# A fused decoder layer on eight cores: mask rows made on ScalarE, and weight rounding moved between periods of the attention loop

## The chip, the cores and the metric

The kernel runs on the 8 cores of one Trainium2 chip. Two cores share one sequence of the batch of four, and each does one half (256) of its 512 tokens. No core talks to another. The metric is the device time of the slowest core in microseconds. Five engines matter in the text: TensorE (PE; its weight loads are shown apart as PEld), VectorE (DVE), ScalarE (ACT), GpSimd (POOL) and SyncE (SP), which issues the DMAs.

## What is computed

The reference is a post-norm decoder layer in float32: latent attention with 16 heads, cross attention to a context of 64 rows, and a mixture of experts, each followed by a residual sum and a layer norm. The change touches the first part and the preparation of the second within it.

```python
q = rms_norm(x @ wq_a, q_a_norm_w) @ wq_b          # 16 heads of 128, half of each rotated (rope)
c, k_pe = split(x @ wkv_a)                          # latent of 128, shared rotated keys of 64
kv = rms_norm(c, kv_a_norm_w) @ wkv_b               # k_nope 64 and v 128 for each head
attn = softmax(qs @ ks.T * SCALE); out = attn @ v
x = layernorm(x + concat_heads(out) @ wo)
...
k = _ln(y @ Wk + bk, kn_w, kn_b)                    # cross attention: 16 heads of 32, k normed per head
x = layernorm(x + xattn(x, ctx)); x = layernorm(x + ffn(x))
```

## The kernel before

Every product is made of three: each operand is split into a high part of reduced precision (`_hi`, fp32r) and the rest (`_lo`), and hi*hi, hi*lo and lo*hi are summed. So each tile that goes into a product is first rounded (mostly by ScalarE, a Copy into the `_hi` tile) and then has its rest made by a subtraction (VectorE for what comes from PSUM, GpSimd for weights and for the rotated queries).

Each engine has its own program, written out by hand in `attention_phase`, and they meet by semaphores alone. After a prologue (the latents, the first pair's queries and keys) each engine runs a loop over `period(n)`, n = 0 to 15, one for each head. In period n TensorE turns the two halves of head n's probabilities (`turn`, L460) with the scores of head n + 1 between them (`scores`, L445), adds head n - 2 to the output (`output`, L496), makes the values of head n - 1 (`values`, L485), projects the queries (even n, `q_project`, L415) or the keys (odd n, `k_project`, L426) of a later pair of heads, and weighs the latents by the turned probabilities (`weigh`, L474). VectorE finds the maxima (`neg_max`, L871), normalises (`inv` L876, `probs` L880) and makes the rests `pT_lo` (L885), `ol_lo`, `o_lo` and `k_lo`. ScalarE copies the turned probabilities (`pT_hi`, L715), takes the exponentials (L708, two a period, one for each half of the core's tokens), and rounds values, latents, queries and keys.

Heads go in pairs j = 0 to 7. A pair's query and key weights are 640 columns (`wqk_raw`, rounded into `wqk_hi` by `split_qk`, L704, rest `wqk_lo` on GpSimd, L1034), and its value and output weights are 1280 columns in two parts of 640 (`wvo_raw`, `wvo_hi` by `split_vo`, L697, `wvo_lo` on GpSimd, L1045). Both are double-buffered: SP issues the load of pair j when GpSimd has made the rest of pair j - 2. The order of all this within a period is that of the code: for ScalarE in its `period` (L732 on), for GpSimd in its loop over n. In period 1 ScalarE rounds the query/key weights of pair 4 last, in period 2 both parts of pair 1's V/O weights between the two exponentials. From pair 2 on the first part of a pair's V/O weights is rounded at the end of an odd period and the second in the middle of the next even one. In period 2 GpSimd waits for the rounded queries (`q_hi`), makes `q_lo`, then the two parts of `wvo_lo` of pair 1, then `wqk_lo` of pair 4.

`make_small` on VectorE, at the end of period 2, makes two small things that are used only once after the last period: the masked bias rows `mask_b` (four strips of 16 columns of `head_mask`, each times the key norm's bias, one scalar per partition) and `row_head` (a sum over 16 columns of the identity). `project_bias` on TensorE multiplies `mask_b` with the context's keys, and VectorE multiplies its result with `row_head`.

```python
            def make_small():
                ...
                dve.tensor_scalar(mask_b[:, :, 0:XH], head_mask[:, :, 0:XH], ln_wb[:, 1, 0:1], None, ALU.mult)\
```

The cross attention and the experts follow behind a barrier of all engines of the core (the end of the block), and are not touched.

Of the kernel before, what the change touches and what calls it, by code (L numbers as in the profile page):

```python
# [8 lines left out]
ACT = mybir.ActivationFunctionType  # L9
ALU = mybir.AluOpType  # L10
# [19 lines left out]
PAIRS = H // 2  # L30
QK_W = 2 * DK + 2 * DK + 2 * NOPE
VO_W = 2 * VD + 2 * D


XH, HD = 16, 32
# [72 lines left out]
def attention_phase(nc, kept, dram):  # L108
# [8 lines left out]
    with ExitStack() as ctx:  # L117
# [89 lines left out]
            "ident_made", "padded", "rows_kept", "small_made", "ctx_kept", "xwkv_loaded", "xwq_loaded", "kv_done", "kv_kept", "kv_parts",  # L207
            "k_copied", "q0_turned0", "q0_turned1", "q0_hi", "q0_lo0", "q0_lo1", "k_scaled", "turned_k",
            "xwq_hi_kept", "xwq_lo_kept")}
# [139 lines left out]
        def _(pe):  # L349
# [182 lines left out]
            def project_bias():  # L532

                pe.wait_ge(s["kv_parts"], 2)
                pe.wait_ge(s["small_made"], 4)
                for d in range(DT):
                    mm = pe.matmul(TR[1][:, d * KEYS:(d + 1) * KEYS], mask_b[:, d, :], kT[:, d, :], start=True,
                                   stop=True)
                mm.then_inc(s["turned_k"], 1)
# [59 lines left out]
        def _(act):  # L599
# [111 lines left out]
            def keep_turned(n, t):  # L711
                act.wait_ge(s["turned"], QT * n + t + 1)
                if n:
                    act.wait_ge(s["ol_done"], n)
                act.activation(pT_hi[:, :, t * P:(t + 1) * P], TR[t][:, :].rearrange("p (k q) -> p k q", k=TT),  # L715
                               ACT.Copy).then_inc(s["pT_hi_kept"], 1)
# [14 lines left out]
            def period(n):  # L731
                j = n // 2 + 2  # L732
                keep_turned(n, 0)
                if n == 0:
                    split_vo(0, 0)
                    split_vo(0, 1)
                    keep_k(1)
                keep_turned(n, 1)
                if n + 1 < H:
                    softmax(n + 1, 0)  # L740
# [6 lines left out]
                if n == 1:  # L747
                    split_qk(3)
                if n == 2:
                    split_vo(1, 0)  # L750
                if n % 2 == 0 and 0 < j - 2 < PAIRS - 1:
# [9 lines left out]
                keep_latent(n)  # L761
                if n % 2 == 1 and j + 2 < PAIRS:
                    split_qk(j + 2)
                if n > 1 and n % 2 == 1 and j - 1 < PAIRS:
                    split_vo(j - 1, 0)
# [64 lines left out]
        def _(dve):  # L830
# [66 lines left out]
            def period(n):  # L897
# [16 lines left out]
                split_latent(n)  # L914
                if n == 2:
                    make_small()
                if n == KEYS_PERIOD - 1:
# [15 lines left out]

            def make_small():

                dve.wait_ge(s["context_loaded"], 64)
                dve.wait_ge(s["padded"], 3)
                dve.tensor_scalar(mask_b[:, :, 0:XH], head_mask[:, :, 0:XH], ln_wb[:, 1, 0:1], None, ALU.mult)\
                   .then_inc(s["small_made"], 1)

                dve.wait_ge(s["ident_made"], 2)
                dve.tensor_reduce(row_head[:, :], ident[:, 0:XH].rearrange("p (d h) -> p h d", d=DT), AX.X, ALU.add)\
                   .then_inc(s["small_made"], 1)
# [55 lines left out]
            dve.wait_ge(s["turned_k"], 2)  # L999
            dve.wait_ge(s["small_made"], 5)  # L1000
            cube = [P, DT, P // HD, KEYS]
# [29 lines left out]
        def _(pool):  # L1031
# [66 lines left out]
            for n in range(H):  # L1098
# [7 lines left out]
                if n and n % 2 == 0 and j + 1 < PAIRS:  # L1106
                    if j > 1:
                        split_vo(j, slice(0, VO_W // 2))
                    take_rest_of_q(pool, j + 1)
                    if j == 1:  # L1110
                        split_vo(j, slice(0, VO_W // 2))
                    split_vo(j, slice(VO_W // 2, VO_W))
                    if j + 3 < PAIRS:
                        split_qk(j + 3)
# [1061 lines left out]
```

## Time and profile before

| | |
|---|---|
| median of 3 runs | 251.49 us (251.23 to 251.86) |
| the profiled execution's own time | 251.74 us |
| its span, first to last instruction, slowest core (6) | 249.9 us |
| spans of the eight cores | 248.5 to 249.9 us |
| busy in the span: PE, DVE, ACT, POOL | 235.0, 194.6, 157.4, 168.2 us |
| the attention loop's periods 0 to 15 on TensorE | 33.4 to about 134 us |
| granted TensorE clock, mean of the core | 0.999 |

The profiled execution took 1.8 us more than its span; that part lies before the first and after the last instruction. Times in the timelines below count from the start of the span. A bracket behind a row is the time for which the engine stood idle ahead of it, and the instruction that ended it.

### The profile page before, as it was taken

What the parts mean: (1) busy time and instruction counts of PE and PEld (TensorE: products, weight loads), DVE (VectorE), ACT (ScalarE), POOL (GpSimd) and SP (SyncE); (2) the same over time, 40 slices, a digit from 0 to 9 for tenths busy, and PEclk for the clock granted to TensorE, in tenths of its full rate; (3) what the DMA queues carried; (4) which work ended last, traced back from release to release, by engine and by line L of the source; (5) the groups of instructions that cost most, each with busy time, mean ns of one, the idle gap of its engine ahead of it and who ended that gap; (6) DMA issues with size and microseconds to landing.
All of it is one profiled execution on the core that took longest, in us unless ns stands there. A gap on an engine that the chain in (4) does not pass through costs nothing. (4 is left out here: it accounts for less than half of the span.)

```text
span 249.9 us, 4452 instructions; the slowest of 8 cores (248.5 to 249.9 us)
## 1 busy us (share of the span) xinstructions
PE 235.0 (94%) x1508; PEld 206.0 (82%) x1508; DVE 194.6 (78%) x385; ACT 157.4 (63%) x329; POOL 168.2 (67%) x164
## 2 busy tenths in 40 slices
PE   7899799999999999999999999989899998999991
PEld 7798568888889888987888599668699997999990
DVE  4367888989898989898994666976538999995734
ACT  2177887887788888887775445557667364344432
POOL 5366888979897979887598377734217965976220
PEclk9999999999999999999999999999999999999999
DMA  7789437656240404040001357300452653552002
GB/s 147 226 229 282 162 84 172 171 176 182 77 143 34 127 0 130 0 126 4 0 1 29 142 179 210 129 0 7 164 199 85 205 217 94 161 159 97 1 0 84
DMA packets 11091, 28.95 MB, mean 116 GB/s; under 512 B 2582, under 2 KB 4758, under 8 KB 10044
## 3 DMA queue, kind: packets, MB, share of 16 engines
q1 hardware_dynamic: 11068, 28.66, 38.6%
q8 instruction: 12, 0.20, 0.4%
q14 instruction: 11, 0.09, 0.1%
HBM read 26.69 MB, written 0.52 MB: 109 GB/s over the span
## 5 line engine op out<-in xcount | busy, mean ns | idle before, releaser
L1624 POOL TENSOR_TENSOR gu_lo<-gu_raw,gu_hi 128x512 fp32r<-128x512 f32 (+1 forms) x24 | 31.7, 1347 | 9.0 <-ACT gu_hi L1613 7.7
L708 ACT ACTIVATE X<-X,neg_max 128x512 f32<-128x512 f32 x32 | 21.1, 660 | 12.9 <-DVE neg_max L871 12.7
L1045 POOL TENSOR_TENSOR wvo_lo<-wvo_raw,wvo_hi 128x640 fp32r<-128x640 f32 (+2 forms) x16 | 25.0, 1570 | 2.6 <-ACT wvo_hi L697 2.6
L880 DVE TENSOR_SCALAR probs<-X,inv 128x512 f32<-128x512 f32 x32 | 24.0, 751 | 1.1
L885 DVE TENSOR_TENSOR pT_lo<-TR,pT_hi 128x512 fp32r<-128x512 f32 x32 | 21.9, 684 | 1.8 <-ACT pT_hi L715 1.7
L2018 POOL TENSOR_TENSOR fh_lo<-h,fh_hi 128x256 fp32r<-128x256 f32 x12 | 10.3, 862 | 18.7 <-DVE fh_hi L1897 18.7
L871 DVE TENSOR_REDUCE neg_max<-X 128x1 f32<-128x512 f32 x32 | 21.8, 680 | 0.3 <-PE X L445 0.3
L1746 PE MATMUL GU<-xT_hi,gu_hi 128*128 128x256 f32 x84 | 21.1, 283 | 0.0
L1746 PE MATMUL GU<-xT_hi,gu_lo 128*128 128x256 f32 x84 | 21.0, 282 | 0.0
L460 PE MATMUL TR<-ident,probs 128*128 128x128 f32 x128 | 19.6, 275 | 1.4 <-DVE probs L880 0.7
L715 ACT ACTIVATE pT_hi<-TR 128x512 fp32r<-128x512 f32 x32 | 18.2, 600 | 2.8 <-PE TR L460 2.7
L460 PEld LDWEIGHTS TR<-ident,probs 128*128 128x128 f32 x128 | 14.7, 141 | 6.0 <-DVE probs L880 3.3
L474 PE MATMUL M<-pT_hi,c_hi 128*128 128x256 f32 x64 | 18.2, 284 | 0.2 <-DVE pT_lo L885 0.2
L474 PE MATMUL M<-pT_hi,c_lo 128*128 128x256 f32 x64 | 18.1, 283 | 0.0
L474 PE MATMUL M<-pT_lo,c_hi 128*128 128x256 f32 x64 | 18.1, 282 | 0.0
L1746 PEld LDWEIGHTS GU<-xT_hi,gu_hi 128*128 128x128 f32 x84 | 16.0, 191 | 0.3
L1746 PEld LDWEIGHTS GU<-xT_hi,gu_lo 128*128 128x128 f32 x84 | 16.0, 191 | 0.3
L445 PE MATMUL X<-k_hi,q_hi 128*128 128x512 f32 x32 | 15.2, 475 | 0.9 <-DVE q_lo L262 0.9
L1034 POOL TENSOR_TENSOR wqk_lo<-wqk_raw,wqk_hi 128x640 fp32r<-128x640 f32 x8 | 12.5, 1575 | 3.6 <-ACT wqk_hi L704 3.6
L241 POOL TENSOR_TENSOR q_lo<-q_rot,q_hi 128x512 fp32r<-128x512 f32 x7 | 9.1, 1293 | 8.6 <-ACT q_hi L673 8.6
L1841 ACT ACTIVATE silu<-GU,bias 128x256 f32<-128x256 f32 x12 | 5.7, 474 | 13.4 <-PE GU L1746 11.6
L1643 DVE TENSOR_TENSOR dn_lo<-dn_raw,dn_hi 128x1024 fp32r<-128x1024 f32 x8 | 13.2, 1646 | 0.6 <-ACT dn_hi L1638 0.4
(408 smaller groups left out, 835.7 us busy)
## 6 DMA issues: line engine op xcount, KB each, us to landing
gu_raw<-in_wgu_dram SPq DMA_DIRECT2D x6, 1024.0 KB, 6.1
wvo_raw<-in_wvo_dram SPq DMA_DIRECT2D x8, 640.0 KB, 6.0
dn_raw<-in_wdn_dram SPq DMA_DIRECT2D x6, 512.0 KB, 6.3
wqk_raw<-in_wqk_dram SPq DMA_DIRECT2D x8, 320.0 KB, 6.6
stage<-in_x_dram SPq DMA_DIRECT2D x2, 512.0 KB, 10.3
stage<-in_xwkv_dram SPq DMA_DIRECT2D x1, 1024.0 KB, 7.6
stage<-in_xwq_dram SPq DMA_DIRECT2D x4, 256.0 KB, 5.3
xwv<-in_xwkv_dram SPq DMA_DIRECT2D x2, 512.0 KB, 7.5
```

The costliest lines, as they stand in the source:

```text
L445: mm = pe.matmul(S[t][:, :], lhsT, rhs, start=i == 0, stop=i == 2)
L460: mm = pe.transpose(TR[t][:, k * P:(k + 1) * P], probs[:, t, k * P:(k + 1) * P], ident[:, :])
L474: mm = pe.matmul(latent, lhsT, rhs, start=k == 0 and i == 0, stop=k == TT - 1 and i == 2)
L708: act.activation(S[t][:, :], S[t][:, :], ACT.Exp, bias=neg_max[:, n % 2, t:t + 1], scale=1.0, accum_out=total[:, n % 2, t:t + 1]).then_inc ...
L715: act.activation(pT_hi[:, :, t * P:(t + 1) * P], TR[t][:, :].rearrange("p (k q) -> p k q", k=TT), ACT.Copy).then_inc(s["pT_hi_kept"], 1)
L871: dve.tensor_reduce(neg_max[:, n % 2, t:t + 1], S[t][:, :], AX.X, ALU.max, negate=True)\
L880: dve.tensor_scalar(probs[:, t, :], S[t][:, :], inv[:, n % 2, t:t + 1], None, ALU.mult)\
L885: dve.tensor_tensor(pT_lo[:, :, t * P:(t + 1) * P], TR[t][:, :].rearrange("p (k q) -> p k q", k=TT), f32(pT_hi[:, :, t * P:(t + 1) * P]), ...
L1045: pool.tensor_tensor(wvo_lo[:, j % 2, cols], wvo_raw[:, j % 2, cols], f32(wvo_hi[:, j % 2, cols]), ALU.subtract).then_inc(s["wvo_lo_kept"], 1)
L1624: op = pool.tensor_tensor(gu_lo[:, k % 2, d, 0:width(k)], gu_raw[:, k % 2, d, 0:width(k)], f32(gu_hi[:, k % 2, d, 0:width(k)]), ALU.subtract)
L1643: dve.tensor_tensor(dn_lo[:, k % 2, :, :], dn_raw[:, k % 2, :, :], f32(dn_hi[:, k % 2, :, :]), ALU.subtract).then_inc(s["dn_lo"], 1)
L1746: mm = pe.matmul(GU[k % 2 * HT + a][:, u * NQ:(u + 1) * NQ], lhsT, rhs, start=i == 0, stop=i == len(steps) - 1)
```

## The change

Four edits. ScalarE rounds the first V/O part of pair 1 at the end of period 1, as for the other pairs, and no longer in period 2; GpSimd splits it ahead of `q_lo` in period 2, as for the other pairs. ScalarE rounds the query/key weights of pairs 4 to 7 behind the second copy of turned probabilities of periods 2, 4, 6 and 8, and no longer at the end of periods 1, 3, 5 and 7. ScalarE makes `mask_b` at the end of period 13 (an ACTIVATE with a scale per partition), with a semaphore of its own, `mask_made`, for which `project_bias` waits. VectorE keeps the sum `row_head`, now at the end of period 12.

```diff
...
@@ -532,7 +532,7 @@
             def project_bias():
 
                 pe.wait_ge(s["kv_parts"], 2)
-                pe.wait_ge(s["small_made"], 4)
+                pe.wait_ge(s["mask_made"], 1)
                 for d in range(DT):
                     mm = pe.matmul(TR[1][:, d * KEYS:(d + 1) * KEYS], mask_b[:, d, :], kT[:, d, :], start=True,
                                    stop=True)
@@ -736,6 +736,8 @@
                     split_vo(0, 1)
                     keep_k(1)
                 keep_turned(n, 1)
+                if n and n % 2 == 0 and j + 1 < PAIRS:
+                    split_qk(j + 1)
                 if n + 1 < H:
                     softmax(n + 1, 0)
                 if n == 0:
@@ -746,8 +748,6 @@
                     split_q(j - 1)
                 if n == 1:
                     split_qk(3)
-                if n == 2:
-                    split_vo(1, 0)
                 if n % 2 == 0 and 0 < j - 2 < PAIRS - 1:
                     split_vo(j - 2, 1)
                 if n + 1 < H:
@@ -759,9 +759,12 @@
                 if n % 2 == 1 and j < PAIRS:
                     keep_k(j)
                 keep_latent(n)
-                if n % 2 == 1 and j + 2 < PAIRS:
-                    split_qk(j + 2)
-                if n > 1 and n % 2 == 1 and j - 1 < PAIRS:
+                if n == 13:
+                    act.wait_ge(s["context_loaded"], 64)
+                    act.wait_ge(s["padded"], 3)
+                    act.activation(mask_b[:, :, 0:XH], head_mask[:, :, 0:XH], ACT.Copy, scale=ln_wb[:, 1, 0:1])\
+                       .then_inc(s["mask_made"], 1)
+                if n % 2 == 1 and j - 1 < PAIRS:
                     split_vo(j - 1, 0)
                 if n == KEYS_PERIOD:
                     act.wait_ge(s["centred"], 3 + 3 * DT + 3)
@@ -912,8 +915,8 @@
                 if n % 2 == 1 and n // 2 + 2 < PAIRS:
                     split_k(n // 2 + 2)
                 split_latent(n)
-                if n == 2:
-                    make_small()
+                if n == 12:
+                    sum_mask()
                 if n == KEYS_PERIOD - 1:
                     dve.wait_ge(s["kv_kept"], 1)
                     dve.wait_ge(s["centred"], 3 + 3 * DT)
@@ -931,13 +934,7 @@
             def sum_heads(heads, means, done):
                 dve.tensor_reduce(means, heads, AX.X, ALU.add).then_inc(done, 1)
 
-            def make_small():
-
-                dve.wait_ge(s["context_loaded"], 64)
-                dve.wait_ge(s["padded"], 3)
-                dve.tensor_scalar(mask_b[:, :, 0:XH], head_mask[:, :, 0:XH], ln_wb[:, 1, 0:1], None, ALU.mult)\
-                   .then_inc(s["small_made"], 1)
-
+            def sum_mask():
                 dve.wait_ge(s["ident_made"], 2)
                 dve.tensor_reduce(row_head[:, :], ident[:, 0:XH].rearrange("p (d h) -> p h d", d=DT), AX.X, ALU.add)\
                    .then_inc(s["small_made"], 1)
@@ -997,7 +994,7 @@
             split_values(H - 1)
 
             dve.wait_ge(s["turned_k"], 2)
-            dve.wait_ge(s["small_made"], 5)
+            dve.wait_ge(s["small_made"], 4)
             cube = [P, DT, P // HD, KEYS]
             dve.tensor_tensor(bk[:, :, :, :],
                               TR[1][:, 0:DT * KEYS].rearrange("h (d k) -> h d k", k=KEYS).unsqueeze(2).to_broadcast(cube),
@@ -1104,11 +1101,8 @@
                 if n == KEYS_PERIOD:
                     less_means(heads_of(k_sel[:, :]), 3 + 3 * DT)
                 if n and n % 2 == 0 and j + 1 < PAIRS:
-                    if j > 1:
-                        split_vo(j, slice(0, VO_W // 2))
+                    split_vo(j, slice(0, VO_W // 2))
                     take_rest_of_q(pool, j + 1)
-                    if j == 1:
-                        split_vo(j, slice(0, VO_W // 2))
                     split_vo(j, slice(VO_W // 2, VO_W))
                     if j + 3 < PAIRS:
                         split_qk(j + 3)
```

ScalarE from the end of period 1 to the second exponential of period 2, before (`wqk_hi` are rounded query/key weights, `wvo_hi` rounded V/O weights, `pT_hi` the turned probabilities, the rows with `total` the exponentials):

```order
L723 ACTIVATE ol_hi<-M,norm_w 128x256
L704 ACTIVATE wqk_hi<-wqk_raw 128x640
L715 ACTIVATE pT_hi<-TR 128x4x128 x2
L708 ACTIVATE X,total<-X,neg_max 128x512
L729 ACTIVATE o_hi<-TR 128x256
L673 ACTIVATE q_hi<-q_rot 128x512
L697 ACTIVATE wvo_hi<-wvo_raw 128x640 x2
L708 ACTIVATE X,total<-X,neg_max 128x512
```

and after the change:

```order
L723 ACTIVATE ol_hi<-M,norm_w 128x256
L697 ACTIVATE wvo_hi<-wvo_raw 128x640
L715 ACTIVATE pT_hi<-TR 128x4x128 x2
L704 ACTIVATE wqk_hi<-wqk_raw 128x640
L708 ACTIVATE X,total<-X,neg_max 128x512
L729 ACTIVATE o_hi<-TR 128x256
L673 ACTIVATE q_hi<-q_rot 128x512
L697 ACTIVATE wvo_hi<-wvo_raw 128x640
L708 ACTIVATE X,total<-X,neg_max 128x512
```

One V/O copy has moved up to the end of period 1, and the query/key copy has moved from there to a place behind `pT_hi` and ahead of the first exponential.

GpSimd in period 2, before (`q_lo` is the rest of the rotated queries):

```order
L236 TENSOR_TENSOR q_rot<-q_cos,q_swap 128x512
L241 TENSOR_TENSOR q_lo<-q_rot,q_hi 128x512
L1045 TENSOR_TENSOR wvo_lo<-wvo_raw,wvo_hi 128x640 x2
L1034 TENSOR_TENSOR wqk_lo<-wqk_raw,wqk_hi 128x640
L223 TENSOR_TENSOR q_cos<-q_raw,tab 128x512
```

and after:

```order
L236 TENSOR_TENSOR q_rot<-q_cos,q_swap 128x512
L1042 TENSOR_TENSOR wvo_lo<-wvo_raw,wvo_hi 128x640
L241 TENSOR_TENSOR q_lo<-q_rot,q_hi 128x512
L1042 TENSOR_TENSOR wvo_lo<-wvo_raw,wvo_hi 128x640
L1031 TENSOR_TENSOR wqk_lo<-wqk_raw,wqk_hi 128x640
L223 TENSOR_TENSOR q_cos<-q_raw,tab 128x512
```

The two V/O parts stood together behind `q_lo`; the first stands ahead of it now.

ScalarE at the end of period 13, after (`ol_hi` is the rounded latent):

```order
L708 ACTIVATE X,total<-X,neg_max 128x512
L723 ACTIVATE ol_hi<-M,norm_w 128x256
L765 ACTIVATE xmask_b<-head_mask,xln_wb 128x4x16
L697 ACTIVATE wvo_hi<-wvo_raw 128x640
L715 ACTIVATE pT_hi<-TR 128x4x128 x2
L708 ACTIVATE X,total<-X,neg_max 128x512
```

The row with `xmask_b` is new; before, `wvo_hi` followed `ol_hi` at once.

## Rows read from the trace of the kernel before

**Rows 1.** the page's part 1: busy us (share of the span) xinstructions
```profile
PE 235.0 (94%) x1508; PEld 206.0 (82%) x1508; DVE 194.6 (78%) x385; ACT 157.4 (63%) x329; POOL 168.2 (67%) x164
```

**Rows 2.** TensorE's waits, 30 to 150 us: line, releaser, us, times, longest
```profile
PE TR L460 <- DVE probs L880: 0.7, 2, 0.5
PE TR L460 <- DVE o_lo L895: 0.5, 3, 0.2
```

**Rows 3.** timeline of TensorE, L460, periods 3 to 8: start, us, work, [idle before]
```profile
52.77 0.60 PE L460 MATMUL TR<-ident,probs 128*128 128x128 f32 x4
...
54.55 0.66 PE L460 MATMUL TR<-ident,probs 128*128 128x128 f32 x4 [0.49 <-DVE probs L880]
...
59.86 0.63 PE L460 MATMUL TR<-ident,probs 128*128 128x128 f32 x4
...
66.60 0.60 PE L460 MATMUL TR<-ident,probs 128*128 128x128 f32 x4
...
72.97 0.60 PE L460 MATMUL TR<-ident,probs 128*128 128x128 f32 x4
...
74.10 0.60 PE L460 MATMUL TR<-ident,probs 128*128 128x128 f32 x4
...
79.61 0.60 PE L460 MATMUL TR<-ident,probs 128*128 128x128 f32 x4
...
85.72 0.60 PE L460 MATMUL TR<-ident,probs 128*128 128x128 f32 x4
```

**Rows 4.** timeline of ScalarE, periods 1, 2 and 4
```profile
47.45 0.73 ACT L704 ACTIVATE wqk_hi<-wqk_raw 128x640 fp32r<-128x640 f32 x1
48.08 1.07 ACT L715 ACTIVATE pT_hi<-TR 128x512 fp32r<-128x512 f32 x2
50.02 0.66 ACT L708 ACTIVATE X<-X,neg_max 128x512 f32<-128x512 f32 x1 [0.87 <-DVE neg_max L871]
...
51.48 1.36 ACT L697 ACTIVATE wvo_hi<-wvo_raw 128x640 fp32r<-128x640 f32 x2
...
64.02 0.66 ACT L708 ACTIVATE X<-X,neg_max 128x512 f32<-128x512 f32 x1 [0.87 <-DVE neg_max L871]
```

**Rows 5.** timeline of VectorE, end of period 2
```profile
53.74 0.75 DVE L880 TENSOR_SCALAR probs<-X,inv 128x512 f32<-128x512 f32 x1
...
54.80 1.25 DVE L938 TENSOR_SCALAR xmask_b<-head_mask,xln_wb 128x64 f32<-128x64 f32 x1
...
56.06 0.67 DVE L885 TENSOR_TENSOR pT_lo<-TR,pT_hi 128x512 fp32r<-128x512 f32 x1
```

**Rows 6.** timeline of GpSimd, period 2
```profile
51.67 1.29 POOL L241 TENSOR_TENSOR q_lo<-q_rot,q_hi 128x512 fp32r<-128x512 f32 x1 [2.12 <-ACT q_hi L673]
52.92 3.07 POOL L1045 TENSOR_TENSOR wvo_lo<-wvo_raw,wvo_hi 128x640 fp32r<-128x640 f32 x2
```

**Rows 7.** timeline of VectorE, periods 4, 12, 13 and 14
```profile
62.70 0.69 DVE L885 TENSOR_TENSOR pT_lo<-TR,pT_hi 128x512 fp32r<-128x512 f32 x1 [0.30 <-ACT pT_hi L715]
...
66.92 0.16 DVE L876 RECIPROCAL inv<-total 128x1 f32<-128x1 f32 x1 [0.55 <-ACT X L708]
...
119.78 0.69 DVE L885 TENSOR_TENSOR pT_lo<-TR,pT_hi 128x512 fp32r<-128x512 f32 x1 [0.55 <-ACT pT_hi L715]
...
125.21 0.68 DVE L885 TENSOR_TENSOR pT_lo<-TR,pT_hi 128x512 fp32r<-128x512 f32 x1
...
128.46 0.42 DVE L895 TENSOR_TENSOR o_lo<-TR,o_hi 128x256 fp32r<-128x256 f32 x1
128.91 0.16 DVE L876 RECIPROCAL inv<-total 128x1 f32<-128x1 f32 x1
```

**Rows 8.** timeline of ScalarE, period 11, period 14, behind period 15
```profile
109.30 0.38 ACT L729 ACTIVATE o_hi<-TR 128x256 fp32r<-128x256 f32 x1 [0.39 <-PE TR L485]
...
124.45 0.59 ACT L715 ACTIVATE pT_hi<-TR 128x512 fp32r<-128x512 f32 x1
...
134.64 0.40 ACT L778 ACTIVATE kT<-QK,xln_wb 128x64 f32<-128x64 f32 x1
```

More of the change, by code:

```diff
@@ L207, in attention_phase @@
             "ident_made", "padded", "rows_kept", "small_made", "ctx_kept", "xwkv_loaded", "xwq_loaded", "kv_done", "kv_kept", "kv_parts",
-            "k_copied", "q0_turned0", "q0_turned1", "q0_hi", "q0_lo0", "q0_lo1", "k_scaled", "turned_k",
+            "k_copied", "q0_turned0", "q0_turned1", "q0_hi", "q0_lo0", "q0_lo1", "k_scaled", "turned_k", "mask_made",
             "xwq_hi_kept", "xwq_lo_kept")}
```

## The prediction

> **What bounds the kernel now.** I read the page's busy table first. TensorE is busy for nearly the whole span and the other engines are not [rows 1], so what an edit elsewhere is worth has to be read from the places where TensorE stands still. The change touches the attention stage only, so the second view is that of TensorE's waits there. They are small: two waits for the normalised probabilities and three for `o_lo` [rows 2]. Third, TensorE's own timeline shows where they fall. Each of the 16 periods starts with the turning of the first half of the probabilities (L460), and the distance between two such starts is the length of a period. An even period with a query projection takes 79.61 - 72.97 = 6.64 us and an odd one with a key projection 85.72 - 79.61 = 6.11 us; inside a period the second turning starts 74.10 - 72.97 = 1.13 us after the first [rows 3]. These are the lengths at which TensorE has no gap. Against them:
>
> - period 3 takes 59.86 - 52.77 = 7.09 us, 0.98 too long; its second turning is 54.55 - 52.77 = 1.78 us behind the first, 0.65 too late, so 0.33 is lost after it;
> - period 4 takes 66.60 - 59.86 = 6.74 us, 0.10 too long;
> - period 5 takes 72.97 - 66.60 = 6.37 us, 0.26 too long [rows 3].
>
> Together 1.34 us. Periods 6 to 9 have nothing to give back, so the change can win there only slack.
>
> **Why those periods are long.** In period 2 ScalarE works through both halves of pair 1's V/O weights, 1.36 us, between the first and the second exponential [rows 4]; VectorE's reciprocal behind the second exponential comes late, and the probabilities end at 53.74 + 0.75 = 54.49 us, just ahead of the late turning at 54.55 [rows 3, 5]. Then VectorE makes the masked bias rows, 1.25 us for 64 columns, before it can split the turned probabilities of period 3 at 56.06 [rows 5]: this is the lateness that comes out as the 0.33 and the 0.10. In period 4 VectorE stands 0.30 us for ScalarE's copy of the turned probabilities and 0.55 for the second exponential [rows 7]: ScalarE had rounded query/key weights and V/O weights at the end of period 3, and is late for what follows.
>
> **The change, part by part.**
>
> *Pair 1's first V/O half goes from period 2 to the end of period 1, and the rounding of pair 4's query/key weights from there to period 2.* At the end of period 1 one 640-column copy stands in for another (0.73 against half of 1.36, the same), so the copies of the turned probabilities still start at 48.08 [rows 4]. In period 2 the weights now stand ahead of the first exponential, where ScalarE waits 0.87 us for the maximum: 48.08 + 1.07 = 49.15, plus 0.63 (half the 1.36, less overlap) is about 49.8, ahead of 50.02 [rows 4]. I cost it at nothing; its cover is 0.2 us, and without cover it delays the exponential by up to 0.63. The second exponential has one weight copy fewer ahead of it and starts 0.63 earlier. The probabilities end at 54.49 - 0.63 = 53.86, and TensorE wants them at 52.77 + 1.13 = 53.90. So the 0.65 goes, with 0.04 us to spare. Worth **0.65**.
>
> *The bias rows leave VectorE in period 2.* 1.25 us go (the small sum behind them too, 0.1). The split at 56.06 is then bound by ScalarE's copy, over 1 us earlier, and the whole chain of VectorE behind it with it. Worth the **0.33 and 0.10** of periods 3 and 4.
>
> *Query/key weights of pairs 5 to 7 move from the end of periods 3, 5, 7 into periods 4, 6, 8.* ScalarE comes to the turned probabilities 0.63 earlier, VectorE's 0.30 goes, the first and the second exponential move up by about as much, and the weights go into the gap ahead of the first exponential, 0.87 in period 4 too [rows 4], now 0.87 + 0.63 - 0.30 = 1.2. The second probabilities of period 4 move up by 0.3 at least, and period 5 lacked 0.26 [rows 3]. Worth **0.26**; in periods 6 and 8 only slack. The next late thing is TensorE's own order: ScalarE waits for the values, as at 109.30 [rows 8].
>
> *GpSimd splits the first V/O half of pair 1 ahead of `q_lo`.* It idles 2.12 us there before 51.67, and one half is about 3.07 / 2 = 1.5 us [rows 6]. It fits if the half starts before 50.1, and ScalarE has rounded it by 48.2. Later than that it pushes `q_lo`, which ends at 52.96 and which the scores need at about 53.1, right behind the start of the turning at 52.77 [rows 3, 6]; the price would be up to 1.5. Taken as nothing. GpSimd ends period 2 some 1.5 us earlier, and the loads that SP holds until a split is done start earlier or at the same time; none is issued later.
>
> *The small sum (`row_head`) goes to the end of period 12.* VectorE idles 0.55 there [rows 7]; the sum needs 0.17. Nothing; without cover it would cost 0.17.
>
> *ScalarE makes the bias rows at the end of period 13.* No row shows this operation on ScalarE. The nearest is the same shape from PSUM with scale and bias from memory, 0.40 us [rows 8]; the farthest is VectorE's 1.25 [rows 5]. I take 0.40, the same engine. The copy at 124.45 then starts 0.35 later, ends at 125.40 instead of 125.05, and VectorE's split moves from 125.21 to 125.45. From there VectorE has no gap until `o_lo` at 128.46, 0.42 us; neighbours overlap by some 0.1 (47.45 + 0.73 against 48.08 [rows 4]), so the reciprocal could have started at 128.79 and did at 128.91 [rows 7]: 0.12 of slack, and TensorE loses 0.24 - 0.12 = **0.12**. At 1.25 the copy ends at 126.2, the split is 1.0 late, and TensorE loses 0.9; the other end is 0. TensorE reads the rows only after period 15, 11 us later.
>
> The Trainium skill (ScalarE: Activation LUTs, What ACT_TABLE_LOAD costs) puts an ACTIVATE at 186 ns, 93 ns for each pointer operand and 0.833 ns a column; an estimate from it is 0.33 us here, by which this term would be 0.05 and the sum 250.45. The Trainium skill (SBUF — State Buffer, Who interferes with whom) says VectorE and GpSimd share a port pair as a lock, while ScalarE never waits; the trace agrees so far as VectorE's 64 columns end at 56.05 when GpSimd's pair ends at 55.99 [rows 5, 6]. By that rule the 1.25 was mostly waiting and doesn't follow the operation to ScalarE; without it the first rival below applies.
>
> **Sum.** 0.65 + 0.33 + 0.10 + 0.26 - 0.12 = 1.22 us. The profiled execution took 251.74 us, which becomes 250.52; the median of the runs is 0.25 below it, so 250.3. Behind the attention stage everything starts at a barrier and only moves up.
>
> **Rivals.**
>
> 1. *The bias rows are slow by their shape* (four strips of 16 columns) on any engine. For it: 1.25 us for 64 columns, where 512 columns take 0.75 [rows 5]. Against it: 0.40 for the same strips on ScalarE [rows 8]. Net 1.34 - 0.9 = 0.44 faster, 251.05. Chance 0.05.
> 2. *Part of the gain stays out.* The 0.65 has 0.04 us to spare, and periods 12 and 13, which wait for `o_lo` [rows 2], may take time back, as VectorE sums there too. Against: in period 11 ScalarE waits for TensorE [rows 8], so the engines meet TensorE's time again. If half of it goes, 250.9. Chance 0.14.
> 3. *Slower: the weights ahead of the first exponential hold it up.* Place: periods 2, 4, 6, 8 on ScalarE. If the copy of the second turned half ends later than now, so that the gap is under 0.63, each exponential is late, and behind it the rounding of q, GpSimd's `q_lo`, and the second probabilities. At the full 0.63: the 0.65 stays, periods 5, 7 and 9 get 3 x 0.63 = 1.89, only 0.43 is won, 0.12 lost: 1.6 slower, 253.1. It loses more than the rest wins from about 0.4 a period. Against: the gaps of 0.87 [rows 4]. Chance 0.04.
> 4. *The change does not do what it says in time*: VectorE or TensorE is held by something that the trace shows only once these waits are gone, and nothing changes: 251.4. Chance 0.05.
>
> **How the numbers follow.** The forecast has 0.72. A measurement of this kernel tells about 0.3% from no change, 0.75 us, so faster means below 250.74. The forecast and a part of rival 2 (0.06) lie there: faster 0.78. The rest of rival 2 and rivals 1 and 4 are within: 0.18. Slower 0.04. The likeliest case alone: 249.9 to 250.7 (the bias rows from 0 to 0.3, the runs' own spread). The range over the cases is 249.6 to 251.3: up to rivals 1, 2 and 4 nearly, and down by the runs' spread and by slack that shortens periods 12 and 13.
>
> **What would show it.** On TensorE's timeline period 3 takes 6.1 to 6.2 us, its second turning 1.13 to 1.2 behind the first, period 4 takes 6.64, period 5 6.11. ScalarE's gap ahead of the first exponential of the even periods shrinks from 0.87 but stays above zero; the bias rows take 0.3 to 0.4 on ScalarE; VectorE's split of period 14 waits some 0.2 us for it. Wrong would be a first exponential in period 2 behind 50.1, `q_lo` of pair 2 behind 53.1, or a period 12 to 15 that is over 0.3 us longer than now.

## The result, and the profile after

The changed kernel takes 250.75 us (median of 11 runs) where the kernel before takes 251.60 (median of 11 runs beside them), 0.85 us less. The ratio is 0.9962, 95% interval 0.9943 to 0.9980, which is 0.96 us faster (0.50 to 1.43): its middle lies a little beyond the 0.3% that can be told from no change, its near end does not. The prediction had 1.22 us of gain.

| | before | after |
|---|---|---|
| span of the profiled execution, slowest core | 249.9 us (core 6) | 249.3 us (core 5) |
| spans of the eight cores | 248.5 to 249.9 | 247.2 to 249.3 |
| period 3 / its second turning behind the first | 7.09 / 1.78 | 6.21 / 1.16 |
| period 4 | 6.74 | 6.64 |
| period 5, by core 0 to 7 | 6.36 to 6.37 on all | 6.14, 6.11, 6.20, 6.72, 6.47, 6.70, 6.56, 6.27 |
| periods 12, 13, 14 | 6.27, 6.10, 5.46 | 6.28, 6.12, 5.53 |

Periods 3 and 4 came out as forecast. Period 5 did not, and it differs from core to core: on the eight cores of one execution, periods 2 to 5 together take from 25.62 to 26.23 us against 26.86 before. The metric is the slowest core. In this execution that is core 5, which has a long period 5 and also enters the loop last, at 33.42 us (the others at 31.81 to 32.88); core 3, whose period 5 is as long, has a span of 248.7 us. The page's busy table:

```profile
PE 233.2 (94%) x1508; PEld 204.9 (82%) x1508; DVE 194.1 (78%) x384; ACT 158.9 (64%) x330; POOL 168.1 (67%) x164
```

The waits of core 5, the slowest, 30 to 150 us (engine, line, releaser: us in total, times, longest):

```profile
POOL q_swap L227 <- DMA q_swap<-q_raw: 2.0, 1, 2.0
...
PEld X L445 <- POOL q_lo L241: 0.7, 2, 0.5
...
PE TR L460 <- DVE o_lo L898: 0.6, 3, 0.2
...
PE X L445 <- POOL q_lo L241: 0.3, 1, 0.3
...
PE TR L460 <- DVE probs L883: 0.2, 1, 0.2
```

TensorE's wait for the probabilities [rows 2] went from 0.7 to 0.2 us. New are the first row, GpSimd's for a transfer, and TensorE's for `q_lo`. TensorE's timeline of that core shows where (start, us, work, [idle before]):

```profile
52.73 0.60 PE L460 MATMUL TR<-ident,probs 128*128 128x128 f32 x4
...
53.89 0.66 PE L460 MATMUL TR<-ident,probs 128*128 128x128 f32 x4
...
58.94 0.60 PE L460 MATMUL TR<-ident,probs 128*128 128x128 f32 x4
...
65.58 0.60 PE L460 MATMUL TR<-ident,probs 128*128 128x128 f32 x4
66.50 0.50 PE L445 MATMUL X<-k_hi,q_hi 128*128 128x512 f32 x1 [0.31 <-POOL q_lo L241]
...
67.29 0.60 PE L460 MATMUL TR<-ident,probs 128*128 128x128 f32 x4
...
72.28 0.60 PE L460 MATMUL TR<-ident,probs 128*128 128x128 f32 x4
```

The wait that stood at the second turning of period 3 [rows 3] is gone. In period 5 the scores of head 6, the first of pair 3, start 66.50 - 65.58 = 0.92 us behind the turning; in period 3 the same step took 53.08 - 52.73 = 0.35. ScalarE, core 5, is as foreseen:

```profile
48.04 1.08 ACT L715 ACTIVATE pT_hi<-TR 128x512 fp32r<-128x512 f32 x2
48.99 0.75 ACT L704 ACTIVATE wqk_hi<-wqk_raw 128x640 fp32r<-128x640 f32 x1
49.98 0.66 ACT L708 ACTIVATE X<-X,neg_max 128x512 f32<-128x512 f32 x1 [0.24 <-DVE neg_max L874]
...
62.13 0.66 ACT L708 ACTIVATE X<-X,neg_max 128x512 f32<-128x512 f32 x1 [0.19 <-DVE neg_max L874]
```

The gap of 0.87 us [rows 4] has become 0.24 and 0.19: the weights fit in, and the first exponential stands as far behind the second copy as before. The cause of period 5 is on GpSimd, core 5:

```profile
49.47 1.58 POOL L1042 TENSOR_TENSOR wvo_lo<-wvo_raw,wvo_hi 128x640 fp32r<-128x640 f32 x1
51.63 1.30 POOL L241 TENSOR_TENSOR q_lo<-q_rot,q_hi 128x512 fp32r<-128x512 f32 x1 [0.59 <-ACT q_hi L673]
...
55.94 1.28 POOL L223 TENSOR_TENSOR q_cos<-q_raw,tab 128x512 f32<-128x512 f32 x1
59.21 1.28 POOL L227 TENSOR_TENSOR q_swap<-q_swap,tab 128x512 f32<-128x512 f32 x1 [1.99 <-DMA q_swap<-q_raw]
60.58 1.29 POOL L236 TENSOR_TENSOR q_rot<-q_cos,q_swap 128x512 f32<-128x512 f32 x1
...
63.62 1.59 POOL L1042 TENSOR_TENSOR wvo_lo<-wvo_raw,wvo_hi 128x640 fp32r<-128x640 f32 x1
65.14 1.30 POOL L241 TENSOR_TENSOR q_lo<-q_rot,q_hi 128x512 fp32r<-128x512 f32 x1
```

The V/O half stands ahead of `q_lo` and costs it nothing (51.63 here, 51.67 before [rows 6]), and GpSimd is through period 2's work 1.5 us earlier, as predicted (`q_cos` starts 55.94 - 52.73 = 3.21 us behind period 3's turning, before 4.71). But then it idles 1.99 us for the halves of pair 3's queries that SP swaps by four small DMAs (`swap`, L286), and from 59.21 on it has no gap until `q_lo` ends at 66.44, when TensorE already waits. Before, it came to that swap at 58.73 and found it done. This is the tile's own view of those four DMAs, after the change, core 5 (issue times, then the time from issue to landing):

```profile
L296 SPq DMA_DIRECT2D q_swap<-q_raw x4: 526/576/583, 53.4 to 55.2; - x4
...
DMA to landing us min/median/max: 1.8/1.9/4.0
```

and the same view of the kernel before, core 6:

```profile
L296 SPq DMA_DIRECT2D q_swap<-q_raw x4: 525/592/592, 54.0 to 55.9; - x4
...
DMA to landing us min/median/max: 1.8/1.8/1.9
```

The last of the four lands 4.0 us after its issue in place of 1.9. That holds for all eight cores after (3.3 to 4.0) and for none before (1.9).

The records of the semaphore and of the DMA packets say what is late. Each of the four DMAs adds 16 increments. On core 5, 63 of the 64 are recorded by 57.06, 1.88 us after the last issue (55.18); the 64th comes at 59.15, and GpSimd starts at 59.21. Of the last DMA's 32 packets of 1 KB, 30 begin by 56.68. Two begin at 57.96 and 58.07. This is the DMA view of that stretch, 57 to 58.2 us (besides 15 packets of the V/O load, of 5 KB, it holds the two of 1 KB and one of 4 bytes):

```profile
DMA packets 18, 0.08 MB, mean 66 GB/s; under 512 B 1, under 2 KB 3, under 8 KB 18
```

Between the two groups stands one packet of another queue, 16 KB long, whose kind the profile calls `instruction`; in the view of 56 to 60 us:

```profile
q8 instruction: 1, 0.02, 1.5%
```

It runs from 57.00 to 57.98, and the first of the two late packets begins as it ends. Before the change, on core 6, it runs from 60.48 to 62.42, behind the swap. How much of the lateness TensorE pays follows a line. Take x, the start of GpSimd's `q_swap` (L227) behind the first turning of period 3. In this trace and in cores 4 to 7 of the same kernel's below, 5.58 to 5.87 gives a period 5 of 6.11 to 6.14; 6.04 gives 6.27, 6.24 gives 6.47, 6.31 gives 6.56, 6.48 gives 6.70. Beyond about 5.87 us each tenth costs a tenth.

On the chips of the experiments below, some of the cores ran under the full clock in every execution, of the kernel before too, and set the whole time (on the first chip 263.3 us for the change again, 262.9 for the kernel before), so what is compared there is cores 4 to 7.

### The profile page after: what moved, and what is told of

It reads as the page before. It is cut to its first block and busy times, and to the rows that moved or that the text cites. A ratio compares the mean times of both kernels' runs of the same rounds, so it can differ in the third digit from the quotient of the medians.

```text
span 249.3 us, 4452 instructions; the slowest of 8 cores (247.2 to 249.3 us)
## 1 busy us (share of the span) xinstructions
PE 233.2 (94%) x1508; PEld 204.9 (82%) x1508; DVE 194.1 (78%) x384; ACT 158.9 (64%) x330; POOL 168.1 (67%) x164
## 5 line engine op out<-in xcount | busy, mean ns | idle before, releaser
L460 PE MATMUL TR<-ident,probs 128*128 128x128 f32 x128 | 19.5, 275 | 0.7 <-DVE o_lo L898 0.6
L460 PEld LDWEIGHTS TR<-ident,probs 128*128 128x128 f32 x128 | 15.0, 141 | 4.6 <-DVE probs L883 1.8
L1740 PE MATMUL GU<-xT_lo,gu_hi 128*128 128x256 f32 x84 | 13.5, 283 | 0.0
```

What stands on the lines that cost most here:

```text
L460: mm = pe.transpose(TR[t][:, k * P:(k + 1) * P], probs[:, t, k * P:(k + 1) * P], ident[:, :])
L1740: mm = pe.matmul(GU[k % 2 * HT + a][:, u * NQ:(u + 1) * NQ], lhsT, rhs, start=i == 0, stop=i == len(steps) - 1)
```

## The experiments

Times compared here are the span of the slowest of cores 4 to 7, medians over the runs, and period lengths are those of cores whose clock was full in that stretch. By that measure the kernel before takes 249.7 us (11 runs beside the first four kernels) and 249.6 (29 runs beside the next four). Runs of one kernel spread by 1 to 2 us, so two medians that differ by less than about 0.7 us are not told apart here; the readings rest on the period lengths and waits, each from one execution.

### The change again

No edit.

> The changed kernel itself once more, as the mark for the others. Its first trace shows four periods 2 to 5 that take 25.6 to 26.1 us on TensorE, by core, against 26.9 before, and a wait of GpSimd for the last swap of the queries in period 3 of 1.3 to 2.0 us. Both theories expect the same again: 0.9 to 1.1 us faster than before, ratio about 0.996.

Measured: 248.70 us, 1.0 less than before (resampling the runs gives 0.4 to 1.9). Period 5 takes 6.11, 6.14, 6.51 and 6.11 on cores 4 to 7, GpSimd waits 1.06 to 1.76 us for the swap, and periods 2 to 5 sum to 25.62, 25.63, 25.63 and 26.02. So the late swap is no accident of one execution, and how late it is differs by core. Core 6, with the long period 5, has the shortest span of the four (247.7 us against 247.9 to 248.0), as it enters the loop first: a long period 5 need not be what the metric sees.

### Pair 6's load held until the swap has landed

```diff
             load_vo(3)
+            sp.wait_ge(s["q_swapped"], 64 * 4)
             load_qk(6)
```

> The load of pair 6's query/key weights waits until the swap of pair 3's queries has landed. Theory A (the weight loads that GpSimd's earlier splits set free run behind the last swap and hold its landing up): GpSimd's wait in period 3 falls from 1.3 to 2.0 us to below 0.5, the last swap lands 1.8 to 1.9 us after its issue instead of 3.3 to 4.0, q_lo of pair 3 ends about 1 us earlier, period 5 takes 6.11 us on every core, and the kernel is 0.2 to 0.4 us faster than the change. Theory B (what is in flight ahead of the swap, or pair 3's V/O load behind it, delays it): the wait stays as it is, and the time is that of the change.

Measured: 248.90 us, period 5 6.11 to 6.83, wait for the swap 1.28 to 2.10. Nothing is better; this load is not what delays the swap.

### Pair 3's V/O load held until the swap has landed

```diff
             swap(3)
+            sp.wait_ge(s["q_swapped"], 64 * 4)
             load_vo(3)
```

> The load of pair 3's V/O weights, and with it that of pair 6's query/key weights behind it, waits until the swap has landed. Theory A: the same as with the query/key load held, as both are held. If only the V/O load behind the swap is to blame, GpSimd's wait goes here and not there. Theory B (it comes from what is in flight ahead): it stays at 1.3 to 2.0 us here too.

Measured: 248.20 us, the lowest median of the study: 1.5 under the kernel before, and 0.5 under the change, which is not told from no difference (resampling gives 1.1 under to 0.1 over). TensorE, core 5 (its L461 is the change's L460):

```profile
57.95 0.60 PE L461 MATMUL TR<-ident,probs 128*128 128x128 f32 x4
...
64.60 0.60 PE L461 MATMUL TR<-ident,probs 128*128 128x128 f32 x4
65.72 0.60 PE L461 MATMUL TR<-ident,probs 128*128 128x128 f32 x4
70.71 0.60 PE L461 MATMUL TR<-ident,probs 128*128 128x128 f32 x4
```

and GpSimd of the same core:

```profile
57.24 1.29 POOL L227 TENSOR_TENSOR q_swap<-q_swap,tab 128x512 f32<-128x512 f32 x1 [0.98 <-DMA q_swap<-q_raw]
```

Period 5 is 70.71 - 64.60 = 6.11 us here, and on cores 4 and 7, where GpSimd waits 1.00 to 1.08 and starts 5.5 us behind period 3's turning, under the bound of 5.87. On core 6 it waits 1.58 us, starts at 6.07, and period 5 takes 6.30. So with the load held the last piece is still late, 3.0 us after its issue on three cores and 3.5 on core 6, where the change again had 3.0 to 3.7. That the 640 KB load accounts for the difference is not shown: the instruction packet is there too (it ends 1.84 to 2.45 us after the last issue, in the change again 2.00 to 2.63), and the late landing follows its end by 1.04 to 1.16 us on all eight of these cores.

### GpSimd's old order

```diff
-                    split_vo(j, slice(0, VO_W // 2))
+                    if j > 1:
+                        split_vo(j, slice(0, VO_W // 2))
                     take_rest_of_q(pool, j + 1)
+                    if j == 1:
+                        split_vo(j, slice(0, VO_W // 2))
```

> The change with GpSimd's order of before in period 2: both V/O parts of pair 1 behind q_lo. Theory A: the weight loads start as late as before, the last swap lands in 1.9 us, and GpSimd is busy instead of waiting; q_lo of pair 3 is then held by GpSimd's own work and comes at 58.7 + 6.9 = 65.6 us of the old time, so period 5 loses what the reordering was to save: as much as the change or 0.3 us worse. Theory B: the swap lands late here as well, and the time is 1 us worse than the change.

Measured: 249.15 us, 0.45 above the change, inside the spread of the runs (resampling gives 0.7 under to 1.15 over). GpSimd comes to the swap late, as before the change, and waits only 0 to 0.88 us, but starts later all the same: period 5 takes 6.21 to 7.13, where the change again had 6.11 to 6.51. So this edit, which I had costed at nothing, gains period 5 some 0.1 us on the quickest cores (6.21 against 6.11) and more where the swap is late (7.13 against 6.51), in one execution each; that the time gains 0.45 us by it is not shown.

### Only the bias rows moved

The kernel before with `mask_b` made on ScalarE in period 13 and the sum in period 12, nothing else.

> Only the bias rows on ScalarE in period 13 and the small sum in period 12; all weights as before. By the sum of the prediction the 0.33 us of period 3 and the 0.10 of period 4 go and 0.12 come in periods 14 and 15: 0.3 us faster, and the second turning of period 3 still stands 1.78 behind the first. The rival, that VectorE's 1.25 us lay in slack, gives 0.1 slower.

Measured: 249.25 us; ratio of the whole times 0.9993 (0.9899 to 1.0087). Period 3 takes 6.81 to 6.84 with the second turning still 1.76 to 1.79 behind, period 4 6.64: 0.27 and 0.11 us won, for my 0.33 and 0.10. Period 5 takes 6.19 to 6.47 (6.10 to 6.83 with cores 0 to 3, which were at full clock there too), about as before in the middle, although the chain ahead of it is earlier: GpSimd, whose program is unchanged, now waits 0.57 to 0.85 us for the swap.

### Only the V/O part of pair 1

The kernel before with ScalarE's first half at the end of period 1 and GpSimd's ahead of `q_lo`.

> Only pair 1's first V/O part moved, on ScalarE and GpSimd. ScalarE then has two roundings at the end of period 1, so its copies of the turned probabilities come 0.63 later and the first exponential of period 2 about 0.4; the second comes only 0.2 earlier. Period 3's second turning: 1.5 to 1.6 behind the first instead of 1.78, so 0.2 us faster. If the parts of the change add up by themselves, 0.65 faster.

Measured: 249.80 us, no gain; ratio of the whole times 1.0001 (0.9938 to 1.0064). Period 2 takes 7.12 us in place of 6.66, period 3 6.36, with the second turning at 1.31. ScalarE, core 5, says why:

```profile
46.84 0.73 ACT L704 ACTIVATE wqk_hi<-wqk_raw 128x640 fp32r<-128x640 f32 x1
47.47 0.73 ACT L697 ACTIVATE wvo_hi<-wvo_raw 128x640 fp32r<-128x640 f32 x1
48.10 1.07 ACT L715 ACTIVATE pT_hi<-TR 128x512 fp32r<-128x512 f32 x2
```

Both weight copies stand at the end of period 1, so the turned probabilities are copied 48.10 - 45.50 = 2.60 us behind the start of period 2 (45.50), where before it was 1.97. Period 3 wins 0.73 and period 2 gives 0.46 back. The V/O half needs the place that the query/key copy leaves. Where the swap's lateness does not reach TensorE (cores 4 and 6) periods 2 to 5 still sum to 26.25, 0.63 less than before; core 5, with 2.11 us of wait for it, has 26.99, and the slowest core is what counts.

### Only the query/key weights moved

ScalarE's `split_qk` of pairs 4 to 7 behind `keep_turned(n, 1)` of even periods, nothing else.

> Only the rounding of query/key weights moved into the even periods. Period 5 takes 6.11 instead of 6.37; in period 2 the weights fill ScalarE's gap, both V/O parts stay between the exponentials: period 3 still 7.09. By the sum 0.26 us faster. The rival that the weights hold up the first exponential gives 0.5 to 1.6 slower.

Measured: 249.15 us; ratio of the whole times 0.9955 (0.9904 to 1.0006), not told from 1. Periods 3, 4, 5: 7.07, 6.67, 6.12 to 6.14, in sum 0.33 less than before, 0.23 of it in period 5, for which I had 0.26. No core has a late swap (1.9 us on all eight), and GpSimd's `q_lo` of pair 3 waits for ScalarE, as before, 0.56 us in place of 0.96.

### Four times the bias rows

```diff
+                    for i in range(3):
+                        act.activation(sq_junk[:, 64 * i:64 * i + 64].rearrange("p (d h) -> p d h", d=DT), head_mask[:, :, 0:XH], ACT.Copy, scale=ln_wb[:, 1, 0:1])
                     act.activation(mask_b[:, :, 0:XH], head_mask[:, :, 0:XH], ACT.Copy, scale=ln_wb[:, 1, 0:1])\
```

Three more of the same, into a scratch tile.

> The change with three more copies of the same form ahead of the bias rows in period 13. If the bias rows are on the path as priced (0.24 us late, 0.12 slack), three more at 0.24 to 0.35 each delay TensorE's periods 14 and 15 by 0.7 to 1.0 us, and the kernel is that much slower than the change. If ScalarE has room there, nothing.

Measured: 249.05 us, 0.35 above the change, which ran on another chip; the time settles nothing here, the periods do. ScalarE of core 5, end of period 13:

```profile
120.88 0.82 ACT L766 ACTIVATE sq_junk<-head_mask,xln_wb 128x64 f32<-128x64 f32 x3
121.60 0.34 ACT L767 ACTIVATE xmask_b<-head_mask,xln_wb 128x64 f32<-128x64 f32 x1
121.84 0.72 ACT L697 ACTIVATE wvo_hi<-wvo_raw 128x640 fp32r<-128x640 f32 x1
```

and VectorE's split behind it, same core:

```profile
123.08 0.69 DVE L890 TENSOR_TENSOR pT_lo<-TR,pT_hi 128x512 fp32r<-128x512 f32 x1 [0.73 <-ACT pT_hi L715]
```

Each row instruction moves the next by 0.24 us (121.84 - 121.60). The three take 121.60 - 120.88 = 0.72, the split stands idle for 0.73, and period 14 takes 6.24 us (turnings at 120.65 and 126.89), 0.72 more than with one. So behind the first there is no slack: each further microsecond on ScalarE there is one on TensorE.

### The context weights' load moved away from the swap

```diff
-            load_xwv(0)
             swap(3)
             load_vo(3)
             load_qk(6)
+            load_xwv(0)
             load_xwv(1)
```

> The change, with the load of half of the context's value weights (512 KB) that SP issues 6 us before pair 3's swap moved behind pair 6's query/key load. Theory A (the last piece of the swap is late because it queues behind a large transfer still under way): the last piece lands 1.9 us after its issue as before the change, GpSimd waits 0 to 0.3 us for it in period 3 instead of 1.1 to 2.0, period 5 takes 6.11 us on cores 4 to 7, and the span is some 0.3 us shorter than the change's. Theory B (it is no transfer in flight but something in the moment of the issue): the last piece still lands 3.0 to 4.1 us after its issue and period 5 keeps 6.11 to 6.7.

Measured: the last piece is seen 3.1 to 3.9 us after its issue on all eight cores, and GpSimd waits 1.16 to 1.73 on cores 4 to 7. Theory A falls. In every run of this kernel and the next three, and of the kernel before beside them, one of cores 4 to 7 had a mean clock of 0.984 or less, so their times are left out: what follows shows periods and waits alone.

### The same, and pair 3's V/O load held

```diff
             swap(3)
+            sp.wait_ge(s["q_swapped"], 64 * 4)
             load_vo(3)
```

> The same, and pair 3's V/O load held until the swap has landed, so that nothing but the swap is in flight for several us around it. Theory A: 1.9 us, period 5 6.11 on every core, and the time at least 0.5 us under the change's. Theory B: the last piece lands at 3.0 again, as with the V/O load held alone, and the time is that of that run, 0.5 us under the change.

Measured: 3.4 to 3.6 us on all eight cores, with nothing large in flight (22 GB/s in the 7 us around, on core 5). Period 5, readable at full clock on cores 4 and 5, takes 6.36 and 6.29. A queue behind large transfers is not the base of the lateness. Nor is this run's 3.6 better than the 3.0 to 3.5 of the V/O load held alone, so what that one has over the change may lie in when things meet and not in the bytes. The instruction packet is here as well: it ends 2.2 to 2.5 us after the last issue.

### The change without its V/O part

Pair 1's V/O halves as in the kernel before, on ScalarE and on GpSimd.

> The change without its V/O part: pair 1's first V/O half stays in period 2 on ScalarE and behind q_lo on GpSimd. If the steps of my sum are separate: period 3 keeps the late second turning (1.78) and takes 6.75 to 6.85, period 4 6.64, period 5 6.11, so the 0.65 of the change is what is missing. If the V/O part was only worth what the others left (it gave nothing alone), the time is within 0.2 us of the change's.

Measured, all at full clock: period 3 6.80 to 6.82 with the second turning at 1.75 to 1.77, period 4 6.64 and 6.65, period 5 6.11 on cores 4 and 6 and 6.60 and 6.62 on cores 5 and 7, where the last piece is seen at 3.9. Periods 2 to 5: 26.24 to 26.74, against 25.62 to 26.23 with it. The steps are separate: 1.77 against 1.16 at the second turning is the 0.61 us of the V/O part, once the query/key copy has made room.

### The change without the bias rows' move

`make_small` on VectorE in period 2, as in the kernel before, and the rest of the change.

> The change without the bias rows' move: VectorE makes them in period 2 as before. If the steps are separate: the second turning of period 3 is 1.13 to 1.3 behind the first, period 3 takes 6.5, period 4 6.74, period 2 6.66, and the time is some 0.35 above the change's. If VectorE's 1.25 us only moved with the V/O part (period 2 took 0.46 us more with it alone): period 2 takes 7.1 and the time is 0.7 to 0.9 above the change's, close to the kernel before.

Measured: core 5 in four stretches (busy us of PE, PEld, DVE, ACT, POOL, then the granted clock, DMA share and GB/s):

```profile
45.00:52.00 7.00, 6.81 (x46) 6.27 (x47) 6.29 (x14) 6.71 (x16) 6.35 (x6) 0.97 0.88 255
52.00:59.00 7.00, 7.00 (x40) 6.26 (x39) 6.40 (x15) 4.79 (x11) 4.30 (x4) 0.81 0.46 148
59.00:66.00 7.00, 7.00 (x43) 6.40 (x42) 5.30 (x11) 5.72 (x13) 6.73 (x6) 0.81 0.32 120
66.00:72.00 6.00, 6.00 (x39) 5.30 (x39) 5.67 (x13) 4.21 (x10) 5.83 (x6) 1.00 0.20 43
```

The clock was 0.81 in periods 3 and 4, on all of cores 4 to 7, so the 7.00 and 7.50 us there cannot be read against the others, and the two cases are not told apart by those lengths. What can be read is that period 2 takes 6.65 to 6.78, not 7.1, and that TensorE has no wait at the second turning. And one row, VectorE, core 5, at the end of period 2:

```profile
53.25 0.34 DVE L936 TENSOR_SCALAR xmask_b<-head_mask,xln_wb 128x64 f32<-128x64 f32 x1
```

The same instruction that took 1.25 us before takes 0.34 here. GpSimd of the same core shows what is next to it:

```profile
51.99 1.55 POOL L1043 TENSOR_TENSOR wvo_lo<-wvo_raw,wvo_hi 128x640 fp32r<-128x640 f32 x1
53.50 1.56 POOL L1032 TENSOR_TENSOR wqk_lo<-wqk_raw,wqk_hi 128x640 fp32r<-128x640 f32 x1
```

It ends at 53.59, 0.05 us behind the end of GpSimd's first instruction (53.54). In the run with only the V/O part it took 0.36 and ended 0.06 behind GpSimd's; with only the query/key part 1.26, and 0.05 behind; before the change 1.25, and 0.06 behind [rows 5, 6].

## Why the prediction was right, and where it was not

- **The call and the range.** Faster, 0.96 us for a predicted 1.22, and 250.75 us inside 249.6 to 251.3. That the total came so near is in part luck: what was lost in period 5 was partly made up by the cost of 0.12 in period 14, which did not come. (The 250.45 that the prediction gives by the page's price belongs beside its 250.52, the profiled execution's; in the median's terms it is 250.2.) Neither rival 1 (a slow ScalarE) nor rival 3 (held exponentials) came; rival 2, part of the gain staying out, describes the result best, though not at the place that it named.
- **0.65 in period 3.** 0.61 to 0.62: 1.78 to 1.16 at the second turning, and 1.77 again without the V/O part. The condition that I had written as a remark (one copy stands in for another) is what it hangs on: alone the part costs 0.46 in period 2.
- **0.33 and 0.10 for the bias rows.** 0.27 and 0.11 alone. But by these traces their length came from GpSimd (see the lock below), and the V/O part changes that too. In the run without their move they take 0.34, and the split behind them starts 53.60 - 51.95 = 1.65 us behind period 3's turning, against 54.22 - 52.73 = 1.49 after the change and 3.29 before. So within the whole change most of this gain would have come with the V/O part; that TensorE would have lost nothing without the move is not shown, as the clock was low.
- **0.26 in period 5.** Right as a mechanism: 0.23 alone. In the whole change it arrives on the cores where the swap lands soonest (6.11, 6.14) and is lost on the others, where period 5 takes up to 6.72. This is the step that failed. I had written that GpSimd's earlier end is free and that no load is issued later, and had not listed the next thing that GpSimd waits for: the swap, whose end had been covered by GpSimd's own lateness, 58.73 - (55.9 + 1.9) = 0.9 us of it. The use of that cover alone would have cost nothing: on core 5 the swap, landed after 1.9 us, would have been there at 57.1, and GpSimd is free at 57.22. What costs is that the swap itself lands 2.1 us later, beside an instruction packet that stood behind it before; no row that the prediction shows told of that. I had asked what is late next for TensorE and ScalarE alone.
- **GpSimd's order, nothing.** No cost, as said; but not without worth: with the old order period 5 is 6.21 us at best and 7.13 at worst.
- **The small sum, nothing.** Period 12 takes 6.28 for 6.27.
- **The bias rows on ScalarE, 0.12.** They take 0.34 us where I took 0.40, and move the next instruction by 0.24, not 0.35. VectorE's split of period 14 stands 124.61 - 122.90 = 1.71 us behind the turning; it was 125.21 - 123.60 = 1.61 [rows 7]. It moved 0.10 because VectorE's own sum ahead of it covered the rest. Period 14 is 0.07 longer, period 15's second turning 0.06 nearer: net about 0.01, where I had 0.12. The Trainium skill (ScalarE: Activation LUTs, What ACT_TABLE_LOAD costs) led to an estimate of 0.33 us; the trace agrees with 0.34.
- **The lock.** Four traces, on all eight cores of each, show VectorE's 64 columns ending 0.05 to 0.06 us behind the end of the GpSimd instruction beside them, with 0.34 to 1.27 us of length. The Trainium skill (SBUF — State Buffer, Who interferes with whom) calls the port pair a lock between these two engines; the traces agree for this instruction. Other VectorE instructions stand beside GpSimd's without being stretched (0.75 us for `probs` at 53.08, while GpSimd works), so it is not every one.

Where the missing 0.26 us went: of the eight cores, two reach 25.62 and 25.64 us for periods 2 to 5 (I had 26.86 - 1.34 = 25.52), and the longest are 26.22 and 26.23. The mean of the eight is 25.91, 0.98 under before. For the slowest core of the two traces, core 6 before and core 5 after, both of which enter the loop at 33.4 us, periods 2 to 5 took 0.64 us less, and the span is 0.7 shorter. How much of a core's long period 5 the metric sees depends on when that core enters the loop, and so differs from run to run; the split of the 0.26 between the two is not shown.

**What delays the swap.** Two packets of its last DMA do. All fourteen kept traces have records of eight cores, 112 in all. In 83 of them the swap of pair 3 lands 3.0 to 4.9 us after the last issue, and in each of the 83 the last packet but one begins within 0.02 us of the end of the 16 KB instruction packet; the landing follows 0.96 to 1.21 us behind that end, and all increments but the last are there by 1.94 us. In the other 29 it lands 1.9 us after the issue, and the instruction packet begins no earlier than the last of the swap's packets. The kernel before and the one with only the query/key weights moved are among these on all eight cores: there the packet begins 5.5 to 8.6 us behind period 3's turning, in the other twelve 3.3 to 5.0. So it is not pair 6's load, not the context weights' load, and not the bytes in flight that the lateness goes with, but this one packet. This is seen and not tested, as no experiment moved that packet.

**What stays open** is whether the two share a DMA engine (no record names the engine), whose instructions the packet carries, and why it comes some 3 us earlier once the bias rows or the V/O half are moved, even where, as with the bias rows alone, SP's and GpSimd's programs are those of before.

## What to carry to other kernels

When an edit makes an engine arrive earlier, list what it waits for next and how long ago that was ready (here 0.9 us on GpSimd). When a DMA lands late, look at its packets one by one, and at the instruction queue beside them, before blaming the large loads. Parts of a change that trade places in one slot can be worth nothing alone and their full price together; test them by leaving one out as well as by putting one in. With a metric of the slowest core, look at every core: a wait that differs from core to core can cost up to its worst case.

## What the hardware showed that I had not expected

- A 64-column VectorE instruction with a scalar operand from memory takes 0.34 us or 1.26 us, by what is left of the GpSimd instruction beside it, and ends 0.05 us behind that one.
- Two 1 KB packets of a small DMA began only as a 16 KB instruction packet ended, and the DMA landed 3.0 to 4.9 us after its issue in place of 1.9; the landing followed that end by about 1.1 us, even with 22 GB/s in flight around it.
- An ACTIVATE of 64 columns has 0.34 us of length and occupies ScalarE for 0.24 in a row of its kind.
